# A small last product in plain fp32 in place of three passes over split operands

## The edit

The product f = G q of the steps in the middle is one plain fp32 matmul for each graph, from `g_sb` and `q_sb`. The high and low parts of G and q, and the four kinds of instruction that make them, go. G is read directly two steps after it is made, so it has four slots instead of two, and ACT waits for the product of four steps before when it writes a slot. DVE's scaling of q waits for the product before it (`s_f_ps`) and no longer for the low part. The diff, with the removed declarations and the semaphores left out:

```diff
@@ -94,8 +94,7 @@
         counts = sb("counts", [P, 2])
         be = sb("be", [P, 2])
         edges_be_t = sb("edges_be_t", [P, 2, P])
-        g_sb = sb("g_sb", [P, 2, 2, P])
-        g_split = [sb(f"g_{part}", [P, 2, 2, P], fp32r) for part in ("high", "low")]
+        g_sb = sb("g_sb", [P, 4, 2, P])
 
         x_t = [sb(f"x_t_{part}", [P, 2, KD, P], fp32r) for part in ("high", "low")]
         yb = [sb(f"yb_{part}", [P, 2, D], fp32r) for part in ("high", "low")]
...
@@ -372,21 +362,11 @@
                     widen(gamma_wide, gamma_col)
                 if live(i, c - 2):
                     inverse_root(i, c - 2, rstd_h[:, :], veps_h, s_veps_h, s_rstd_h)
-                if splits_q(i, c - 2):
-                    if later(i, c - 2, 1):
-                        pool.wait_ge(s_f_ps, nth(i, c - 3, 2, 1))
-                    for g in range(2):
-                        pool.wait_ge(s_q_hi, nth(i, c - 2, 2, g))
-                        low_part(q_split[LOW][:, g], q_sb[:, g], q_split[HIGH][:, g], s_q_lo)
                 if is_step(i, c, 1):
                     pool.wait_ge(s_w_hi[2], 1)
                     low_part(w2c[LOW][:, :], w2g[:, :], w2c[HIGH][:, :], s_w_lo[2])
                 if live(i, c - 3):
                     inverse_root(i, c - 3, rstd2[:, (c - 3) % 2], veps2, s_veps2, s_rstd2)
-                if splits_q(i, c - 1):
-                    pool.wait_ge(s_g_hi, nth(i, c - 1))
-                    slot = (c - 1) % 2
-                    low_part(g_split[LOW][:, slot], g_sb[:, slot], g_split[HIGH][:, slot], s_g_lo)
                 if live(i, c):
                     inverse_root(i, c, rstd1[:, :], veps1, s_veps1, s_rstd1)
                 if live(i, c - 1) and not is_last(i, c - 1):
...
@@ -466,11 +446,6 @@
                     nc.scalar.activation(parts[HIGH][:, k], banks[k][:, :], ACT.Copy).then_inc(s_w_hi[n], 1)
 
             def step(i, c):
-                if splits_q(i, c - 1):
-                    if later(i, c - 1, 2):
-                        act.wait_ge(s_f_ps, nth(i, c - 3, 2, 1))
-                    slot = (c - 1) % 2
-                    nc.scalar.activation(g_split[HIGH][:, slot], g_sb[:, slot], ACT.Copy).then_inc(s_g_hi, 1)
                 if live(i, c):
                     for g in range(2):
                         act.wait_ge(s_y_ps, nth(i, c, 2, g))
...
@@ -482,15 +457,11 @@
                 if is_step(i, c, 1):
                     act.wait_ge(s_centred, 1)
                     nc.scalar.activation(w2c[HIGH][:, :], w2g[:, :], ACT.Copy).then_inc(s_w_hi[2], 1)
-                if splits_q(i, c - 2):
-                    if later(i, c - 2, 1):
-                        act.wait_ge(s_f_ps, nth(i, c - 3, 2, 1))
-                    for g in range(2):
-                        act.wait_ge(s_q, nth(i, c - 2, 2, g))
-                        nc.scalar.activation(q_split[HIGH][:, g], q_sb[:, g], ACT.Copy).then_inc(s_q_hi, 1)
                 if live(i, c):
                     act.wait_ge(s_g_ps, nth(i, c))
-                    nc.scalar.activation(g_sb[:, c % 2], ps_g, ACT.Copy).then_inc(s_g, 1)
+                    if later(i, c, 4):
+                        act.wait_ge(s_f_ps, nth(i, c - 4, 2, 1))
+                    nc.scalar.activation(g_sb[:, c % 4], ps_g, ACT.Copy).then_inc(s_g, 1)
                 if live(i, c + 1):
                     copy_x_t(i, c + 1)
                     scale_adj(i, c + 1)
...
@@ -638,9 +609,7 @@
                     low_yb(i, c, 0)
                 if live(i, c - 2):
                     dve.wait_ge(s_rstd_h, nth(i, c - 2))
-                    if splits_q(i, c - 3) and later(i, c - 2, 1):
-                        dve.wait_ge(s_q_lo, nth(i, c - 3, 2, 1))
-                    elif is_drain(i, c - 1):
+                    if later(i, c - 2, 1):
                         dve.wait_ge(s_f_ps, nth(i, c - 3, 2, 1))
                     scale_q(i, c - 2)
                 if live(i, c):
...
@@ -813,7 +782,7 @@
                     pe.wait_ge(s_x1, nth(i, c, 2, g))
                     for k in range(KD):
                         last = mm(ps_u_t[:, (k * 2 + g) * P:(k * 2 + g + 1) * P], x1[:, g, k * P:(k + 1) * P],
-                                  g_sb[:, c % 2, g, :], start=True, stop=True)
+                                  g_sb[:, c % 4, g, :], start=True, stop=True)
                 last.then_inc(s_u_ps, 1)
 
             def step(i, c):
...
@@ -861,14 +830,12 @@
                         last = product(z_banks(i, c - 1)[m // 2][:, (m % 2) * 2 * P:(m % 2 + 1) * 2 * P], KD,
                                        lambda a, k: w1t[a][:, k, m * P:(m + 1) * P], lambda b, k: u_t[b][:, k])
                         last.then_inc(s_z_ps, 1)
-                if splits_q(i, c - 2):
-
-                    for g in range(2):
-                        pe.wait_ge(s_g_lo, nth(i, c - 2))
-                        pe.wait_ge(s_q_lo, nth(i, c - 2, 2, g))
+                if live(i, c - 2) and not is_drain(i, c):
+
+                    for g in range(2):
+                        pe.wait_ge(s_q, nth(i, c - 2, 2, g))
                         pe.wait_ge(s_pre1, nth(i, c, 2, g))
-                        product(ps_f[g], 1, lambda a, k: g_split[a][:, c % 2, g, :], lambda b, k: q_split[b][:, g, :])\
-                            .then_inc(s_f_ps, 1)
+                        mm(ps_f[g], g_sb[:, (c - 2) % 4, g, :], q_sb[:, g, :], start=True, stop=True).then_inc(s_f_ps, 1)
                 if is_step(i, c, 0):
                     reduce_w2()
                 if live(i, c + 1):
...
@@ -905,7 +872,7 @@
                         pe.wait_ge(s_q, nth(i, c - 2, 2, g))
                         if live(i, c - 3):
                             pe.wait_ge(s_pre2, nth(i, c - 3, 2, g))
-                        mm(ps_f[g], g_sb[:, c % 2, g, :], q_sb[:, g, :], start=True, stop=True).then_inc(s_f_ps, 1)
+                        mm(ps_f[g], g_sb[:, (c - 2) % 4, g, :], q_sb[:, g, :], start=True, stop=True).then_inc(s_f_ps, 1)
 
             turn_x(0, 0)
             turn_w0()
```

More of the change, by code:

```diff
@@ L121, in gnn_hypergraph_kernel @@
         q_sb = sb("q_sb", [P, 2, D])
-        q_split = [sb(f"q_{part}", [P, 2, D], fp32r) for part in ("high", "low")]
         pre2 = sb("pre2", [P, 2, 2, D])
@@ L180, in gnn_hypergraph_kernel @@
         s_g = sem("g_ready")
-        s_g_hi = sem("g_high_ready")
-        s_g_lo = sem("g_low_ready")
         s_x_ps = sem("x_transposed")
@@ L215, in gnn_hypergraph_kernel @@
         s_q = sem("q_ready")
-        s_q_hi = sem("q_high_ready")
-        s_q_lo = sem("q_low_ready")
         s_f_ps = sem("f_in_psum")
@@ L265, in is_drain @@
             return isinstance(i, int) and c >= PAIRS
-        def splits_q(i, c):
-            return live(i, c) and not is_drain(i, c + 2)
         def is_last(i, c):
```

## The program it belongs to

```python
# layer 0
agg = (adj @ x) / max(adj.sum(-1), 1e-6)
x   = layernorm(x + relu(concat([x, agg]) @ W0.T))
# layer 1: two hypergraph convolutions on the same incidence matrix
H   = (adj != 0);  w = adj[0, :]
Dn  = 1 / (H @ w);  Be = 1 / H.sum(0)
conv(v, W, b) = Dn * (H @ (Be * (H.T @ (v @ W.T)))) + b
h   = layernorm(relu(conv(x, W1, b1))) * gamma + beta     # 512 features
y   = conv(h, W2, b2) + x
out = layernorm(x + y)
```

## Where the time went without the edit

| | |
|---|---|
| time before, median of 3 | 478.48 us (478.18 to 478.61) |
| span of the profiled execution | 476.9 us |
| PE busy | 439.3 us (92%) |
| PEld busy | 401.4 us (84%) |
| DVE busy | 426.2 us (89%) |
| ACT busy | 326.8 us (69%) |
| POOL busy | 301.8 us (63%) |
| chain of waits, by engine | DVE 44%, POOL 24%, issue 19%, PE 7%, ACT 3% |
| DVE idle before x1 (L682), waiting for POOL's rstd | 17.6 us in all, 0.58 us in one step looked at |
| one step in mid-run, by the start of the second adj product (240.26 to 254.17 us) | 13.91 us |
| granted TensorE clock | 9 tenths or more in all slices of the span but the last |

### One profiled run, no edit

How to read it: one execution, slowest core, us unless ns; L and a number is a source line. 1 busy time by engine, 2 the same in 40 slices (tenths; PEclk the granted TensorE clock), 3 DMA queues, 4 the chain that set the end, 5 groups by cost and what they waited for, 6 DMA issues and landing times.

```text
span 476.9 us, 10694 instructions
## 1 busy us (share of the span) xinstructions
PE 439.3 (92%) x3172; PEld 401.4 (84%) x3172; DVE 426.2 (89%) x1355; ACT 326.8 (69%) x805; POOL 301.8 (63%) x392
## 2 busy tenths in 40 slices
PE   3989999999999999999999999999999999999993
PEld 3878989988888888888898888988888888888892
DVE  3799999999999999999999999999999999999865
ACT  2675677767677767667777766686766777776672
POOL 1257667766676766676676666676667667667651
PEclk9999999999999999999999999999999999999997
DMA  6411122121122121121212111212211221210001
GB/s 175 96 47 39 35 66 67 45 69 46 57 53 66 44 66 60 44 52 64 58 52 63 49 55 53 66 45 65 61 43 50 66 56 54 67 46 23 24 24 66
DMA packets 38149, 27.14 MB, mean 57 GB/s; under 512 B 4208, under 2 KB 37616, under 8 KB 38128
## 3 DMA queue, kind: packets, MB, share of 16 engines
q1 hardware_dynamic: 38128, 26.89, 19.6%
HBM read 18.49 MB, written 8.39 MB: 56 GB/s over the span
## 4 chain that ended last, share of the span: by engine, by line
DVE 44%; POOL 24%; issue 19%; PE 7%; ACT 3%; DMA 2%; POOLq 1%; SPq 0%; DVEq 0%; ACTq 0%
POOL rstd L355 11%; POOL q_low L359 7%; DVE x L682 7%; DVE h_low L606 7%; DVE picked L558 6%; DVE pre L628 4%; PE bank L805 4%; POOL g_low L359 4%; DVE stats L592 3%; DVE yb_low L611 2%; DVE q_sb L617 2%; PE bank L892 2%; ACT q_high L490 2%; DVE sums L556 2%; DMA w_raw<-in_L_gnn_W_dram 2%
## 5 line engine op out<-in xcount | busy, mean ns | idle before, releaser
L355 POOL TENSOR_TENSOR rstd<-veps,minus_half 128x2 f32<-128x2 f32 x64 | 60.6, 948 | 46.6 <-DVE veps L601 46.6
L435 ACT ACTIVATE h<-bank,b_col 128x256 f32<-128x256 f32 x128 | 53.5, 469 | 23.1 <-PE bank L805 23.1
L892 PE MATMUL bank<-w2c_high,h_high 128*128 128x258 f32 x256 | 68.2, 293 | 0.3 <-ACT h_high L439 0.3
L359 POOL TENSOR_TENSOR q_low<-q_sb,q_high 128x256 fp32r<-128x256 f32 x60 | 43.1, 740 | 35.7 <-ACT q_high L490 35.7
L892 PE MATMUL bank<-w2c_low,h_high 128*128 128x258 f32 x256 | 65.6, 282 | 0.0
L287 POOL TENSOR_TENSOR h_sq<-h_sq 128x256 f32<-128x256 f32 x62 | 52.8, 873 | 16.8 <-ACT h_sq L443 16.8
L606 DVE TENSOR_TENSOR h_low<-h,h_high 128x512 fp32r<-128x512 f32 x64 | 56.9, 889 | 2.2 <-ACT h_high L439 2.1
L892 PE MATMUL bank<-w2c_high,h_low 128*128 128x258 f32 x256 | 49.5, 295 | 9.7 <-DVE h_low L606 9.7
L401 POOL TENSOR_TENSOR x_b<-x,b_half 128x256 f32<-128x256 f32 x64 | 45.9, 739 | 9.1 <-DVE pre L628 8.2
L805 PE MATMUL bank<-u_t_high,w1t_high 128*128 128x256 f32 x256 | 50.7, 280 | 0.0
L805 PE MATMUL bank<-u_t_high,w1t_low 128*128 128x256 f32 x256 | 50.7, 279 | 0.0
(11 more groups left out here) (110 smaller groups left out, 1330.8 us busy)
## 6 DMA issues: line engine op xcount, KB each, us to landing
x_sb<-in_x_dram SPq DMA_DIRECT2D x32, 256.0 KB, 4.5
out_dram<-out_sb SPq DMA_DIRECT2D x32, 256.0 KB, 2.2
adj_sb<-in_adj_dram SPq DMA_DIRECT2D x32, 128.0 KB, 2.1
hub_sb<-in_adj_dram SPq DMA_DIRECT2D x64, 64.0 KB, 4.2
w_raw<-in_L_gnn_W_dram SPq DMA_DIRECT2D x3, 512.0 KB, 4.4
b_rows<-in_L_gnn_b_dram SPq DMA_DIRECT2D x1, 128.0 KB, 4.2
b_col<-in_L_gnn_b_dram SPq DMA_DIRECT2D x1, 2.0 KB, 5.2
gamma_col<-in_L_gnn_gamma_dram SPq DMA_DIRECT2D x1, 2.0 KB, 5.1
```

The lines of the kernel that those rows point to most:

```text
L355: nc.gpsimd.tensor_tensor(rstd, veps[:, :], minus_half[:, :], ALU.pow).then_inc(s_rstd, 1)
L359: nc.gpsimd.tensor_tensor(low, full, high.bitcast(fp32), ALU.subtract).then_inc(s_low, 1)
L435: nc.scalar.activation(h[:, m], z_banks(i, c)[b][:, (m % 2) * 2 * P:(m % 2 + 1) * 2 * P], ACT.Relu, bias=b1_col[:, m:m + 1]).then_inc(s_h, 1)
L892: mm(ps_q[g][:, 0:D + 2], h_split[part][:, m, g, :], w2c[other][:, m, :], start=((part, m, other) == (HIGH, 0, HIGH)), stop=((part, m) == ...
```

## Expected

PE was to become the limit: 0.6 us idle a step less 0.25 us for the longer product leaves 0.35 us, about 10.5 us off 478.5 us. That gives 468 us, between 462.5 and 478.

## On the chip

The edit saved 5.2% of the run time.

The changed kernel takes **453.58 us** (median of 4 runs, 453.05 to 455.29) where the kernel before took 478.55 us in the same session. The ratio is 0.9478, with a 95% interval of 0.9456 to 0.9501: 5.2% faster. The profiled execution has a span of 453.4 us, where it was 476.9 us.

What follows compares the result with a forecast made beforehand.

Steps and rivals of the forecast that it cites:

- The mechanism on DVE: On DVE, veps takes 0.37 and edges_dn 0.86 us while POOL makes q_low; without q_low, DVE gets time back.
- its sum on PE: On PE, 0.6 us idle a step less 0.25 us for the longer product leaves a gain of 0.35 us.
- The estimate of 0.6 us a step: On DVE, with q_low gone, some 0.2 + 0.4 us a step comes back, on the chain of waits.
- PE as a ceiling: DVE can give 0.5 us or more a step, so PE becomes the limit: gain at most 0.35 us, about 10.5 us.
- almost without a gap: In a 13.91 us step before, the chain of waits runs over DVE and POOL; PE is nearly full too.
- The price of plain fp32 on PE: Product f on PE: 4 x 0.24 = 0.96 us a step for 6 x 0.117 = 0.70, about 0.25 us more.
- may shrink: With the statistics earlier, DVE's 0.58 us wait for rstd before x1 may shrink too; no size given.
- The way to the other side: PE's waits for h_low and yb_low don't shrink, edges_dn meets the power, PE's 0.25 us adds fully: 486 us; slower 0.16.

## Looking back

### Why the prediction was wrong

The forecast was 468 us, with 462.5 to 478 as its range. The kernel took 453.58 us, so the direction was right and the gain, 25 us, was more than twice the 10.5 us forecast. The mechanism on DVE was the forecast's; its sum on PE was not right.

**The main cause, and that it was named.** The gain comes from POOL's low part of q (q_low), which ran at the same time as two instructions of DVE, veps (128x2, the variance plus epsilon) and edges_dn (128x256, the scaled incidence matrix), and held them up. This was the forecast's mechanism, and the runs bear it out: with q's split alone put back into the changed kernel, which took 453.58 us, it took 479.25 us, with only two subtractions on POOL in its place, that nobody reads or waits for, 472.10 us, and with q's split put back but its low part one instruction later on POOL 453.74 us. With the split of G put back alone it took 453.76 us. The estimate of 0.6 us a step (0.2 for veps, 0.4 for edges_dn) was also met: 0.37 to 0.17 us and 0.86 to 0.45 us.

**The step that failed: PE as a ceiling.** The forecast took PE's waits for two results of DVE, h_low and yb_low, 18.8 us or 0.6 us a step, as all the slack that PE had, took off 0.25 us for the longer product, and let at most 0.35 us a step through. The step shrank by 0.93 us. PE had more slack than those two columns hold. A step after is 13.19 us with about 0.16 us of waiting before the second adj product; less the 0.17 us that f grew, PE's work in a step before was about 12.86 us at most (an estimate from these rows), and a step before was 14.12 us: some 1.26 us of slack, twice what was counted. Three things hid it:
- The step read was one of the short ones, taken as 13.91 us. Two of every four steps are near 14.26 us, and the mean is 14.12 us.
- The idle column starts at the modelled end of the matmul before. In a step before, the second adj product starts 0.59 us after the last pass of the first one (254.17 and 253.58 us) where passes of that size follow each other every 0.12 us: 0.47 us lost, of which the row told 0.31.
- PE also waited before the product that makes G, for u_t_low and with its loads' wait put down as "issue": from the start of the transposes of x to that product it took 0.79 us in the short step before (0.54 in a long one) and takes 0.43 us after.

One reading of the forecast was too strong as well: it had the chain of waits before run "almost without a gap" over DVE and POOL. They hold 68% of it over the whole span, and 19% is "issue", time in which the engine waited for nothing that the profile shows. Nothing in the sum used it.

**The price of plain fp32 on PE, mis-sized.** Forecast 0.96 us for 0.70 us a step, from recorded durations; measured 0.87 us for 0.70 to 0.71. The Trainium skill's page "FP8 and Floating Point Precision", section "TensorE Precision Notes", says that true FP32 takes 4 passes through the array; by the traces, two graphs in plain fp32 take 0.87 us and three split passes 0.71 us, a ratio of 1.23 where 4 to 3 would be 1.33, so the trace agrees roughly. It did not matter, since this product is not in what sets the step: with the plain product alone and all splits kept the kernel took 479.53 us beside 479.21 us, and with f back at three passes and no splits it took 454.22 us, no less than the 453.58 us of the change.

**What lay beyond the 0.6 us.** Even without the ceiling, 0.6 us a step would have given only some 16 us in 27 steps. The forecast named the 0.58 us for which DVE waits for POOL's rstd before x1 (the scaling that ends layer 0's normalisation) as something that "may shrink", and put it at nothing in the sum; it went to nothing in mid-run (17.6 to 1.2 us in all). Before, DVE began h_low 0.15 us ahead of POOL's power for rstd, the power took 1.06 to 1.09 us and not 0.70, and x1 waited for it. After, DVE comes to h_low early and waits 0.33 us for ACT's h_high, the power runs ahead of it undisturbed (0.69 us), and x1 follows at once. And the forecast did not see at all that POOL's h_sq (sums over the squares of h) hit x1 in two steps of four and h_low in most: x1 fell from 33.1 to 24.2 us of busy time and h_low from 56.9 to 44.3 us, while the compare that makes `edges` and the small `shift` of the last normalisation took 17.4 us of new collisions. The Trainium skill's page "SBUF — State Buffer", section "SBUF: two separate sides", says that DVE and GpSimd share one pair of SBUF ports as an exclusive lock, which a DVE instruction takes in a two-port mode or with two SBUF inputs, and which is held for the whole instruction. Where two large instructions meet, the trace agrees: edges_dn behind a 2.43 us subtraction on POOL took 2.53 us, and 0.42 us alone. Behind the small power on POOL (128x2, 0.69 us) it does not: edges_dn took 0.45 us.

**The way to the other side** (PE's extra 0.25 us added in full, because edges_dn would meet the power of rstd2 in place of q_low) did not come. edges_dn did meet the power, at 244.17 and 244.16 us, and took 0.45 us, and the waits for h_low and yb_low fell from 9.7 and 9.1 to 1.5 and 0.9 us.

**What stays open.** About 7 us of the 25 hang on which of two orders h_sq and x1 fall into, 0.1 us apart. That they do is read from the traces; what of q's way over ACT and POOL shifts them was not tried on its own. What sets the step after the change is read from the timeline and not shown by a run: DVE's second yb_low, PE's second adj product and the first half of the hidden product, ACT's h and h_high, then DVE's h_low and 9.11 us of DVE's work up to the next such yb_low, 13.17 us in all. The runs show only that f on PE is not in it.

### What to carry to other kernels

When DVE and POOL both work from SBUF, cost a POOL instruction by what DVE does at the moment it runs, not by its length: the same 1.4 us cost 18 to 25 us over the kernel or nothing, by one place in POOL's order. So before taking such work out, try moving it beside DVE instructions that read PSUM; here the split of q, moved so in the changed kernel, cost nothing (453.74 us). Whether the kernel before, with its three passes and the split of G, gains as much from that move alone was not run. And take the slack of a pipelined engine from the starts of its instructions over several steps, not from the idle columns of one.

### What the runs showed of the hardware

- Some DVE instructions on SBUF that meet a large POOL instruction on SBUF end only after it. edges_dn (128x256) took 0.42 us alone, 0.86 us beside q_low and 2.53 us beside a 2.43 us subtraction; the compare that makes `edges` took 0.28 us alone and 0.82 us beside POOL's adj_t_low. Even the 128x2 veps went from 0.17 to between 0.37 and 0.50 us.
- Others were not touched. `pre`, which reads a PSUM bank, took 0.74 us for two with g_low or q_low beside it and without. The statistics (BATCH_NORM_STATS2), which read one SBUF tile, kept a mean of 410 to 412 ns in every kernel, and the row sums of adj (TENSOR_REDUCE, 128x256 in SBUF) took 0.41 us with POOL's 0.73 us x_b beside them.
- It holds the other way too: POOL's power took 0.70 us alone and 1.06 to 1.09 us when h_low had started just before it.
- But the power, tiny in data (128x2) and 0.69 us long, hardly holds DVE up: edges_dn, started 0.01 us after it, took 0.45 us. So this instruction's recorded length is not the time for which it blocks.
- Plain fp32, 128x256, two graphs: 0.87 us on PE; three split passes: 0.71 us; granted clock 9 tenths of full speed or more in all slices but the last of either kernel.
